# Reordering GpSimd's work inside the attention batches, with a wait for the split of the row maxima

**Trace summary.** One profiled execution on the slowest core, in us unless ns is written; L12 is line 12 of the kernel. 1 busy time (PEld: TensorE's weight loads), 2 busy tenths in 40 slices (PEclk: granted clock), 3 DMA queues, 4 the chain that ended last, 5 costly groups with the idle time before them and its releaser, 6 DMA issues.

```text
span 1133.3 us, 31528 instructions
## 1 busy us (share of the span) xinstructions
PE 1079.1 (95%) x12962; PEld 588.3 (52%) x12962; DVE 808.6 (71%) x1514; ACT 711.8 (63%) x943; POOL 552.5 (49%) x688
## 2 busy tenths in 40 slices
PE   3898999999999999999999999999999999999987
PEld 2534334444344444898898988544444344444432
DVE  7897999999999998222222222699999999999910
ACT  2634667667767767444444444677776776777686
POOL 2325587787878860000000000367786777874623
PEclk9999999999999999999999999999999999999999
DMA  5776544627456286778878777346637456274110
GB/s 172 248 259 203 175 131 140 205 83 210 146 169 204 78 259 200 225 225 233 236 226 235 236 229 223 93 114 174 189 84 227 130 169 199 75 210 114 35 38 20
DMA packets 134645, 193.21 MB, mean 170 GB/s; under 512 B 13718, under 2 KB 107766, under 8 KB 134454
## 3 DMA queue, kind: packets, MB, share of 16 engines
q1 hardware_dynamic: 125126, 170.99, 50.3%
q0 software_dynamic: 9376, 20.20, 5.9%
HBM read 118.69 MB, written 72.35 MB: 169 GB/s over the span
## 4 chain that ended last, share of the span: by engine, by line
PE 83%; DVE 12%; ACT 2%; DMA 2%; issue 1%; SPq 1%; ACTq 0%
PE psV L994 17%; PE psS L950 17%; PE psM L950 14%; PE psS L1069 11%; PE psX L950 6%; PE psS L1082 6%; DVE mx L1241 5%; PE psS L1058 5%; DVE xn L1233 2%; PE psX L1026 2%; PE psS L1050 1%; ACT probs L919 1%; DVE stats L1214 1%; PE psV L1111 1%; PE psX L1031 1%
## 5 line engine op out<-in xcount | busy, mean ns | idle before, releaser
L919 ACT ACTIVATE probs<-psS 128x1024 f32<-128x1024 f32 x512 | 501.0, 1022 | 178.4 <-PE psS L950 170.9
L1241 DVE TENSOR_REDUCE mx<-psM 128x1 f32<-128x512 f32 x772 | 504.2, 684 | 43.8 <-PE psM L950 35.4
L950 PE MATMUL psS<-qstack,kstack 75*32 75x512 bf16 x4096 | 315.9, 380 | 3.1 <-ACT probs L919 1.8
L950 PE MATMUL psM<-kstack,qstack 72*32 72x512 bf16 x3088 | 289.2, 382 | 8.2 <-DVE mx L1241 5.1
L707 POOL DMA_INDIRECT w_e<-slot_outs,slots x128 | 122.2, 954 | 338.0 <-ACT probs L919 306.9
L994 PE MATMUL psV<-probs,v_s 128*32 128x512 f32 x2048 | 268.7, 595 | 0.6 <-ACT probs L919 0.6
L950 PEld LDWEIGHTS psM<-kstack,qstack 72*32 72x32 bf16 x3088 | 84.5, 94 | 207.2 <-DVE mx L1241 152.6
L1241 DVE TENSOR_REDUCE mx<-psX 128x1 f32<-128x512 f32 x252 | 171.7, 681 | 5.7 <-PE psX L950 3.7
L950 PEld LDWEIGHTS psS<-qstack,kstack 75*32 75x32 bf16 x4096 | 110.4, 96 | 99.7 <-ACT probs L919 14.7
L1069 PE MATMUL psS<-h,w_e 128*128 128x256 f32 x576 | 148.0, 380 | 0.6 <-ACT h L851 0.6
L1303 DVE TENSOR_TENSOR ys<-psS,w_e 128x256 f32<-128x256 f32 x72 | 30.6, 425 | 159.5 <-PE psS L1082 159.5
(11 more groups left out here) (184 smaller groups left out, 806.3 us busy)
## 6 DMA issues: line engine op xcount, KB each, us to landing
w_e<-in_wall SPq DMA_DIRECT2D x72, 578.0 KB, 4.0
stack_rows<-parts SPq DMA_DIRECT2D x90, 384.0 KB
qstack<-stack_rows SPq DMA_DIRECT2D x64, 288.0 KB
kstack<-stack_rows SPq DMA_DIRECT2D x64, 288.0 KB
xs<-slot_rows SPq DMA_DIRECT2D x72, 128.0 KB, 3.9
slot_outs<-ys SPq DMA_DIRECT2D x72, 128.0 KB, 4.0
qk_f<-qk_rows SPq DMA_DIRECT2D x13, 512.0 KB
xn<-in_x SPq DMA_DIRECT2D x8, 512.0 KB, 5.7
```

The lines of the kernel that those rows point to most:

```text
L919: act.activation(probs[:, u % CH, 2 * half:2 * half + 2, :], psS[:, 2 * half:2 * half + 2, :], ACT.Exp, scale=SCALE).then_inc(s_exp, 1)
L950: mm = pe.matmul(dst[32 * n:32 * (n + 1), :], lhsT[:, 32 * n:32 * (n + 1)], rhs, start=True, stop=True, tile_position=(0, 32 * n))
L1241: dve.reduce_max(mx[:, i % CH, col:col + 1], max_banks[max_bank(g, i)], AX.X).then_inc(s_mx, 1)
```

**Old kernel.**

| | before |
|---|---|
| median of 3 runs | 1127.6 us (1126.46 to 1130.04) |
| profiled execution, its own time | 1135.15 us |
| profiled execution, span | 1133.3 us |
| TensorE (PE) busy | 1079.1 us, 95% |
| VectorE (DVE) busy | 808.6 us, 71% |
| ScalarE (ACT) busy | 711.8 us, 63% |
| GpSimd (POOL) busy | 552.5 us, 49% |
| chain of waits, by engine | PE 83%, DVE 12%, ACT 2%, DMA 2% |

**Computes.**

```python
xn = layernorm(x)                                  # x: 16 x 512 x 128, float32
# attention: 16 heads of 8, softmax(q k^T / sqrt(8)) v, then Wo
# experts: 8 of them, top 2 by the gate, three layers 128 -> 256 -> 256 -> 128 with gelu
return x + attention(xn) + experts(xn)
```

**Change tried.** Five things change, all in the order of work. GpSimd's split of q and k for batch b + 3 moves from unit 6 to unit 3 (to unit 15 in batch 0), batch 6 included, which now runs through the units like the others. At unit 12 GpSimd waits until VectorE's split of the maxima is done. The scatters of rows and spare rows follow tables, behind the split of each batch, and the last ones move into batch 6. Combines in batches before 14 are moved to unit 1 or unit 13 of a batch. SyncE issues the experts' first loads, which wait for all scatters, in the last quarter of batch 6 and not at its start. In `place_slots` two operations move behind a wait; `place_spares` and `place_tiles` move from unit 10 to unit 0.

```diff
--- before.py
+++ after.py
@@ -353,18 +353,30 @@
 
         PACE = 8
 
+        def spread(b, first, n):
+
+            return [UNITS * b + first + i * (UNITS - first) // n for i in range(n)]
+
+        SCATTERED = [11] * 4 + spread(1, 8, 9) + spread(2, 6, 10) + sum([spread(b, 5, 12) for b in range(3, 6)], []) + \
+            [UNITS * 6 + u for u in (0, 0, 1, 1, 6)]
+        SPARED = sum([[UNITS * b + i // 2 for i in range(3)] for b in range(3, 6)], []) + \
+            [UNITS * 6 + 6 + i // 2 for i in range(SPARE - 9)]
+        assert len(SCATTERED) == TILES and len(SPARED) == SPARE
+
         def scatter_unit(t):
-            return 8 + 79 * t // TILES
+            return SCATTERED[t]
 
         def spare_unit(k):
-            return 87 + k // 2
+            return SPARED[k]
 
         def gather_unit(g):
             return UNITS * MOE1 + PACE * g + 2
 
         def combine_unit(g):
             at = max(gather_unit(g) + 7, UNITS * (g + 1) + 6)
-            return at if at % UNITS < MAX_END - 2 else at - at % UNITS + UNITS
+            if at >= UNITS * (NB - 2):
+                return at
+            return at + (1 - at % UNITS if at % UNITS <= 1 else 13 - at % UNITS if at % UNITS <= 13 else UNITS + 1 - at % UNITS)
 
         def stored(b, q):
             return [g for g in range(NB) if isinstance(b, int) and b < NB
@@ -496,19 +508,19 @@
                     v_parked(sp, b + 1)
                     settle(sp)
                     sp.dma_start(v_f[:, :], v_d[b + 1]).then_inc(s_v_in, 16)
-                if moe:
-                    scattered_all(sp)
-                    sp.wait_ge(s_etile, 1)
-                    sp.wait_ge(s_y, AHEAD + PER * (b - MOE0))
-                    settle(sp)
-                    for t in range(WBUFS):
-                        n = PER * (b - MOE0) + t
-                        if t < XBUFS:
-                            load_rows(n, t)
-                        load_weights(expert_of(n), t)
                 if b + 2 < NB:
                     rows_written(sp, b + 2)
                 for q in range(HEADS // QUAD):
+                    if moe and q == 3:
+                        scattered_all(sp)
+                        sp.wait_ge(s_etile, 1)
+                        sp.wait_ge(s_y, AHEAD + PER * (b - MOE0))
+                        settle(sp)
+                        for t in range(WBUFS):
+                            n = PER * (b - MOE0) + t
+                            if t < XBUFS:
+                                load_rows(n, t)
+                            load_weights(expert_of(n), t)
                     for g in stored(b, q) if has_next(b) else ():
                         store_out(g)
                     if b + 2 < NB:
@@ -623,12 +635,12 @@
                     link(pool.tensor_tensor(b_[:, n * NE:], a[:, n * NE:], a[:, :-n * NE], ALU.add))
                     a, b_, n = b_, a, 2 * n
                 pool.tensor_scalar(count, a[:, (TILES - 1) * NE:], 1.0, 0.0, ALU.mult, ALU.add).then_inc(s_count, 1)
-                link(pool.tensor_tensor(rank, a, total, ALU.subtract))
-                link(pool.tensor_tensor(rank, rank, in_tile, ALU.add))
 
                 tiles = sums[:, 0, 0:NE]
                 pool.wait_ge(s_tiles, 1)
                 pool.wait_ge(s_count, 1)
+                link(pool.tensor_tensor(rank, a, total, ALU.subtract))
+                link(pool.tensor_tensor(rank, rank, in_tile, ALU.add))
                 link(pool.tensor_scalar(sums[:, 0, NE:2 * NE], tiles, 1.0, 0.0, ALU.mult, ALU.add))
                 link(pool.tensor_scalar(sums[:, 1, NE:2 * NE], count, 1.0, 0.0, ALU.mult, ALU.add))
                 p, r, n = NE, 2 * NE, 1
@@ -787,8 +799,10 @@
 
                     for n in range(XBUFS):
                         pool.wait_ge(s_yst[n], 16 * AHEAD + 16 * ETILES // XBUFS)
-                for u in range(UNITS if not moe else 0):
+                for u in range(UNITS):
                     now = UNITS * b + u
+                    if u == MAX_END and has_next(b):
+                        pool.wait_ge(s_mp, 4 * (b + 2))
                     for t in range(TILES):
                         if scatter_unit(t) == now:
                             paced(now)
@@ -809,19 +823,14 @@
                         place_v(b + 1)
                         if b == 0:
                             place_slots()
-                    if u == 6 and has_qk(b):
+                    if u == (UNITS - 1 if b == 0 else 3) and has_qk(b):
                         split(b + 3)
                     if u == UNITS // 2:
                         add_bias(b)
-                    if (b, u) == (1, 10):
+                    if (b, u) == (1, 0):
                         place_spares()
-                    if (b, u) == (2, 10):
+                    if (b, u) == (2, 0):
                         place_tiles()
-                if moe:
-                    place_v(b + 1)
-                    split(b + 3)
-                    add_bias(b)
-
 
             batches(body)
```

**After the run.** Slower: a run takes 0.85% more time than it did.

| | before | changed |
|---|---|---|
| median | 1128.05 us (4 runs, 1126.46 to 1130.04) | 1137.69 us (4 runs, 1136.82 to 1142.83) |
| ratio to before | | 1.0085, 95% interval 1.0063 to 1.0108 |
| profiled execution, span | 1133.3 us | 1136.1 us |
| granted clock, mean over the span | 0.995 | 0.990 |

The change costs 9.6 us by the medians (that of before now takes in a fourth run). The two spans differ by 2.8 us only, because the profiled execution of before was longer than the median by 7 us; among other things it holds two stretches at half clock (near 142 and 252 us), with a granted clock of 0.995 where 25 further executions of before had a median of 0.997. So the traces are compared stretch by stretch, not by their spans.

A forecast was written before the change was run, and what follows sets the result against it. TensorE was taken to bound the kernel where the change acts. From 1127.6 us, 12 saved at unit 12, plus 3 for the experts' start and 1 for batch 3's split, gave about 1119.5 us, range 1113 to 1126.5.

The forecast's parts named there:

- What bounds the kernel, and what a slow split costs: Unit 12: TensorE bounds, waiting 13.2 us for VectorE's split, slow (2.21, 2.15 against 0.90 us) beside GpSimd arithmetic, not indirect issues.
- One row was misread: At 383 us GpSimd was said to be mid-split of q and k, in 1.16 us tensor_tensors out of SBUF.
- Nearly all the slow splits become 0.90 us: VectorE's split of the maxima at unit 12: TensorE then hardly waits, removing 11 to 13 of 13.2 us.
- the forecast had left 1 us there: Batch 0: 1 us added for the split of batch 3, now late in that batch.
- The 12 us of the forecast: Saving subtracted from 1127.6 us for TensorE's waits at unit 12, which total 13.2 us.
- The start of the experts, forecast at 3 us and at most 6: Batch 6: expert loads queued at unit 12 behind row writes stall the experts' start up to 6 us, likely 3.
- The forecast's own upper bound for the wait: Experts' start: 3.6 MB at 197 GB/s takes 18 us against 12 us until experts start: up to 6 us stall.
- The strongest way to slower: Experts' start stalls the full 6 us and unit 12 waits return as waits for VectorE's maxima: about 1132 us.

**Why the prediction was wrong.**

The main cause of the slower kernel is the place of the experts' first loads. Put at the end of batch 6 behind six row writes of 384 KB, and nothing else changed, they made the kernel before 11.1 us slower by the medians (1140.4 against 1129.3 us, ratio 1.0081, 1.0051 to 1.0112), as much as the whole change (ratio 1.0085, 1.0063 to 1.0108). In its trace the loss lies in one place: from TensorE's turn of the row maxima in batch 6 to that in batch 7, the stretch that holds the expert stage, it took 325.8 us where before took 316.1, and the changed kernel took 326.2.

- **What bounds the kernel, and what a slow split costs: right.** The forecast said that TensorE waits at unit 12 when GpSimd's arithmetic falls on VectorE's split of the maxima, and not when an indirect DMA issue does. In the batches in which GpSimd's arithmetic was off unit 12, the split took 0.90 us in place of up to 2.5 us and TensorE waited for it 0.6 us at most, scatters and gathers beside it or not. One row was misread: the split of q and k at 382.75 us ran beside no slow split; the slow one of that stretch ran at 343.94 us, beside the earlier part of the same work (343.92 us), so the reading stands. The Trainium skill, SBUF — State Buffer, "Who interferes with whom", has a pair of ports that VectorE and GpSimd share under an exclusive lock, and a VectorE instruction with two SBUF inputs contending with a GpSimd instruction that reads SBUF; the trace agrees: the 0.23 us step took 1.79 us and ended 0.1 us behind GpSimd's addition, while VectorE's `reduce_max` out of PSUM took a mean of 0.68 us in both kernels.
- **"Nearly all the slow splits become 0.90 us": the first step that failed.** It holds for the batches behind the experts: of 4.6 us of wait 0.6 are left, and moving the combines alone made the kernel before 5.5 us faster (ratio 0.9940, 0.9914 to 0.9967). In batches 2 to 4 the q and k split left unit 12, but in batches 3 to 6 GpSimd's bias addition of 1.27 us came onto it, because GpSimd, busy with scatters of 0.96 us and 0.30 us between two, reaches the work of unit 8 at unit 12. From 140 to 440 us the wait was 7.0 us before and 8.3 us after. Batches 5 and 6, clean before, got stalls of 1.30 and 1.50 us. In batch 0 the wait went from 1.01 to 1.61 us, beside GpSimd's sums for the experts' slots; the forecast had left 1 us there, for another reason (the split of q and k for batch 3), which was not tried alone. The forecast looked only at the units at which the diff puts the work, not at the units at which GpSimd gets to it. With the addition behind the wait at unit 13 the changed kernel took 1131.4 us, ratio to before 1.0000. The 12 us of the forecast were 2.7 us in the trace (13.2 us of wait before, 10.5 after).
- **The start of the experts, forecast at 3 us and at most 6: the term that was mis-sized, and the one that decided.** Its mechanism was right. Its size was 11.1 us by the medians when tried alone (9.7 us in the trace): TensorE waited 6.8 us for the rows, against 0.4 before, and the first expert tiles ran at half clock. The forecast's own upper bound for the wait, 3.6 MB at a mean rate against 12 us of attention still to come, was 6 us and so nearly right; it took half of it without a reason, and put nothing for the clock. In the runs the path from the write of the maxima to the first expert matmul took 16.4 to 16.5 us in the changed kernel, in before with the late loads alone and in the changed kernel with the bias addition moved, with a stretch at half clock in it or not, against 9.9 us before; with the bias addition moved, 16.5 us less the 6.6 us of waits for the rows leaves the same 9.9. The half clock behind the wait, from one first-layer matmul group to the next, made it 6.3 us in the changed kernel (452.29 to 458.62) where it was 3.65 before (448.69 to 452.34).
- **The strongest way to slower** had the first half of this (a stall of the experts' start) but added to it waits for VectorE's maxima, which didn't come: TensorE's wait on psM for them fell from 5.1 to 3.3 us. Its time of about 1132 us was still too low.
- **The half clock behind the stall of batch 6** (435 to 445 us) looks like the culprit and isn't: with the bias addition moved, and so the stall and that stretch gone, the experts started the same 16.5 us after the write of the maxima, and the stretch from the turn in batch 6 to that in batch 7 was only 0.7 us shorter. It ran in the shadow of the loads.
- **Why the loads are late:** between the write of the maxima and the fourth expert tile the queue now has to issue both the first loads and the six row writes, and what comes second is late. Before had issued the first loads near 420 us; the same six writes then cost next to nothing, as the rows of the fourth tile behind them kept TensorE waiting for 0.36 us. With the first loads of the changed kernel ahead of the writes TensorE got its first tiles in time and then waited 8.07 us for the fourth (1138.4 us, no gain). With the bias addition and the loads moved and the six writes spread over the expert tiles, the kernel took 1127.0 us where before took 1130.8 (ratio 0.9958, 0.9931 to 0.9985), and 318.3 us from the turn in batch 6 to that in batch 7, 2.2 more than before.

By the medians, the late loads cost 11.1 us and the combines give 5.5, which leaves some 4 of the 9.6 us for the batches ahead of the experts (each ratio is uncertain by some 3 us each way). There the two traces say less at first sight: the waits for the split from 140 to 440 us cost 1.3 us more. But the profiled execution of before was a long one. The kernel with the late loads alone has the code of before up to batch 6, and in its trace, 0.7 us above its median, the same waits were 4.0 us and not 7.0: none in batches 3 and 4, where before waited 1.23 and 1.18 us. So where GpSimd's arithmetic meets the split varies between executions of one program, and against that trace the changed kernel waits 4.3 us more. That is an estimate from one trace, and not all of it shows as time: the turn in batch 6 came at 434.56 us in the changed kernel and at 433.58 in that trace, which also holds a stretch at half clock behind a wait of 2.04 us in batch 5 (mean clock 0.96 from 382 to 428 us). So how the some 4 us come about stays open; whether further stretches at half clock have a part in it, as the granted clock of the changed kernel's four runs (0.987 to 0.992) suggests, was not shown.

**What to carry to other kernels.**

Where an engine works in order and is paced by another, its work is done at the unit that it reaches, not at the unit at which it is written: read from the trace where it runs, then ask what each moved piece pushes onto the sensitive point. The first loads of a new stage belong well ahead of the end of the stage before; moved to its end, they and the large writes there delay each other or the loads that follow, in either order. Price such a move by the path from the trigger to the landing in a row and by the upper end of what you find, and add the clock that a wait of some us costs. When a change has several parts, the small gain of one and the large loss of another are found by putting in each part alone.

**What the runs showed of the hardware that was not expected.**

- The granted clock fell to 0.50 after waits of TensorE as short as 1.50 us (changed kernel, 434.6 us) and 2.02 us (before, 249.2 us), and not after others of 1.64 and 1.47 us in the changed kernel (292.1 and 339.6 us), nor after one of 1.48 us at the same place of batch 6 in the kernel with the first loads ahead of the row writes (434.9 us). The Trainium skill, TensorE: Matmul & The Clock Gate, "What's actually happening", puts the clock down to how busy TensorE has been recently; the traces agree in that these falls follow a wait, and show that a like wait doesn't always bring one.
- A VectorE step that started 0.43 us ahead of the recorded start of GpSimd's addition (432.62 against 433.05 us), and needs 0.23 us, was still held until that addition's end. The record of GpSimd's start is rough, so which of them was first can't be told from it.
- With the six row writes under way the DMAs moved up to 368 GB/s in a 2 us stretch of the changed kernel. In the kernel with the first loads ahead of them the rows of the fourth expert tile, issued behind them at 454.5 us, kept TensorE waiting until 460.7 us, where the median from issue to landing of these loads is 3.9 us.
